# Sparse graph-attention layer: the adjacency cast spread over 13 attention steps in place of 14

### What does this kernel compute?

```python
mask = adj.astype(jnp.float32) + jnp.eye(n)
q, k, v = (h @ W.T + b for W, b in ((Wq, bq), (Wk, bk), (Wv, bv)))      # each as (n, 8, 32)
scores = jnp.einsum('nhd,mhd->hnm', q, k) / jnp.sqrt(32.)
scores = jnp.where(mask[None, :, :] == 0, -1e9, scores)
ctx = jnp.einsum('hnm,mhd->nhd', jax.nn.softmax(scores, axis=-1), v).reshape(n, 256)
h1 = layer_norm(h + ctx @ Wo.T + bo, ln1_g, ln1_b)
ff = jax.nn.relu(h1 @ W1.T + b1) @ W2.T + b2
return layer_norm(h1 + ff, ln2_g, ln2_b)
```

### Which lines change?

```diff
-    LISTED = (0, 7, 17)
+    LISTED = (0, 7, 16)
...
-    CASTS = (3, 3, 4, 3, 3, 3, 2, 3, 3, 2, 3, 3, 3, 2)
+    CASTS = (3, 3, 4, 3, 3, 3, 3, 3, 3, 3, 3, 3, 3)
```

### What did one profiled run look like?

The page is one execution under the profiler, slowest core; times in us unless marked ns, Lnnn a source line. Parts: engine busy times, 40 slices in busy tenths (PEclk is TensorE's granted clock), DMA queues, the critical chain, the costliest instruction groups (busy, mean ns, idle before and its releaser), DMA issues.

```text
span 667.6 us, 8453 instructions
## 1 busy us (share of the span) xinstructions
PE 513.3 (77%) x2354; PEld 390.6 (59%) x2354; DVE 480.8 (72%) x1150; ACT 319.8 (48%) x673; POOL 362.8 (54%) x389
## 2 busy tenths in 40 slices
PE   2899999806554379885969688999999776899990
PEld 1556655504332267663757567777787565787880
DVE  7565547639798978999849998999765979851112
ACT  1433443415664345764683431565655542646541
POOL 6412212157724558563774188788888888531123
PEclk9999999867856688897997888999999987999995
DMA  7999999999999656876882045445552354300001
GB/s 245 374 402 415 411 411 414 399 402 340 413 410 386 247 169 237 303 279 216 332 238 73 7 129 161 139 132 156 179 163 83 89 157 123 103 17 17 17 18 48
DMA packets 49136, 147.78 MB, mean 221 GB/s; under 512 B 13054, under 2 KB 24076, under 8 KB 40896
## 3 DMA queue, kind: packets, MB, share of 16 engines
q0 software_dynamic: 23792, 71.94, 32.1%
q1 hardware_dynamic: 25296, 75.26, 29.8%
HBM read 141.32 MB, written 20.97 MB: 243 GB/s over the span
## 4 chain that ended last, share of the span: by engine, by line
DVE 46%; PE 23%; DMA 10%; issue 9%; POOL 7%; ACT 3%; SPq 1%; POOLq 1%; DVEq 0%; ACTq 0%
DMA adj_i_sb<-in_adj 7%; DVE score L958 7%; DVE ring L957 7%; DVE ring L977 6%; PE bank L1258 5%; PE bank L1244 5%; DVE ring L981 4%; POOL ring L544 4%; PE bank L1135 3%; PE bank L1153 3%; PE bank L1183 2%; DVE words_left L802 2%; DMA ring<-rec_scratch,rec 1%; DVE words L806 1%; PE bank L1137 1%
## 5 line engine op out<-in xcount | busy, mean ns | idle before, releaser
L544 POOL DMA_INDIRECT ring<-rec_scratch,rec x172 | 207.2, 1205 | 52.2 <-issue 51.9
L604 ACT ACTIVATE adj_b_sb<-adj_i_sb 128x2048 bf16<-128x2048 int32 x64 | 121.9, 1906 | 94.2 <-DMA adj_i_sb<-in_adj 90.3
L1244 PE MATMUL bank<-h1T,w_sb 128*128 128x256 f32 x512 | 126.8, 401 | 13.8 <-ACT uT L678 13.8
L1258 PE MATMUL bank<-w_sb,uT 128*128 128x256 f32 x512 | 120.1, 389 | 3.5 <-ACT uT L678 3.4
L1244 PEld LDWEIGHTS bank<-h1T,w_sb 128*128 128x128 f32 x512 | 101.5, 203 | 32.0 <-issue 17.4
L1258 PEld LDWEIGHTS bank<-w_sb,uT 128*128 128x128 f32 x512 | 97.3, 195 | 18.8 <-ACT uT L678 6.1
L1153 PE MATMUL bank<-adj_b_sb,bit_diag 128*128 128x256 bf16 x512 | 78.7, 317 | 26.9 <-DVE adj_b_sb L793 21.6
L678 ACT ACTIVATE uT<-bank,cols 128x256 f32<-128x256 f32 x128 | 58.3, 474 | 73.4 <-PE bank L1244 73.3
L540 POOL DMA_INDIRECT ring<-rec_scratch,rec x32 | 50.2, 1568 | 66.3 <-issue 50.4
L1153 PEld LDWEIGHTS bank<-adj_b_sb,bit_diag 128*128 128x128 bf16 x512 | 56.9, 113 | 45.1 <-issue 23.9
L1135 PE MATMUL bank<-early,ring 128*128 128x512 f32 x128 | 63.8, 623 | 15.7 <-DMA early<-in_bv 11.7
(11 more groups left out here) (145 smaller groups left out, 706.6 us busy)
## 6 DMA issues: line engine op xcount, KB each, us to landing
adj_i_sb<-in_adj SPq DMA_DIRECT2D x64, 1024.0 KB, 9.4
rec_scratch<-y_sb POOLq DMA_DIRECT2D x12, 384.0 KB, 7.0
ring<-in_xT SPq DMA_DIRECT2D x32, 128.0 KB, 11.7
rec_scratch<-uT POOLq DMA_DIRECT2D x10, 384.0 KB, 8.1
rec_scratch<-ring POOLq DMA_DIRECT2D x10, 384.0 KB, 7.3
ring<-rec_scratch,rec POOLq DMA_INDIRECT x204, 5.0
rec_scratch<-in_x POOLq DMA_DIRECT2D x8, 384.0 KB, 9.3
w_sb<-in_w1T SPq DMA_DIRECT2D x1, 1024.0 KB, 12.1
```

The lines of the kernel that those rows point to most:

```text
L544: pool.indirect_dma_start(ring[:, u + 2 + i, :], None, kv_rows, bass.IndirectOffsetOnAxis(rec[:, s, i:i + 1], 0), bounds_check=2 * N - 1, ...
L604: nc.scalar.activation(adj_b_sb[:, i % BB, :], adj_i_sb[:, i % AB, :], ACT.Square, accum_out=row_sum[:, t, half:half + 1]).then_inc(adj_ca ...
L1244: ins = nc.tensor.matmul(ff1_ps_at(u, f), w1_sb[:, k, f * P:(f + 1) * P], h1T[:, k, :], start=k == 0, stop=k == KD - 1)
L1258: nc.tensor.matmul(ff2_bank(u, i)[:, 0:D], uT[:, f, i * P:(i + 1) * P], w2_sb[:, f, :], start=f == 0, stop=False)
```

### How fast was the old version?

| | |
|---|---|
| median of 3 runs | 668.24 us (666.99 to 669.42) |
| the profiled execution, its own time | 669.35 us |
| its span in the trace | 667.6 us |
| TensorE (PE) busy | 513.3 us, 77% |
| VectorE (DVE) busy | 480.8 us, 72% |
| GpSimd (POOL) busy | 362.8 us, 54% |
| ScalarE (ACT) busy | 319.8 us, 48% |
| chain that ended last | DVE 46%, PE 23%, DMA 10%, issue 9%, POOL 7%, ACT 3% |
| gathers at line 544 | 172, mean 1205 ns, idle before them 52.2 us, of which issue 51.9 us |

### Faster or slower?

The kernel needs nearly the same time, 0.49% more.

The changed kernel takes 671.21 us (median of 20 runs, 669.03 to 673.96) against 667.81 us before (median of 20 runs, 665.10 to 669.86): a ratio of 1.0049, with a 95% interval from 1.0035 to 1.0064. It is slower by about 3.3 us.

The account below looks back on a forecast made before the run. VectorE was taken to set the pace up to about 415 us, GpSimd's gathers to run almost back to back from 381 us, TensorE's feed-forward to end the kernel. 668.2 - 6 (list) + 1 (sort) = 663 us, range 659.5 to 668 us.

Parts of the forecast that it names:

- The step that failed: Start of step 13: step 13's list, moved to step 12, fills VectorE's idle time, so VectorE is about 6 us sooner from step 14.
- idle time of VectorE: At the start of step 13 VectorE idles for 7.10 us until ScalarE's third cast of step 12 is done.
- the wait for step 12's third cast stays where it is: Start of step 13: the wait does not move, because that cast follows the feed-forward's copies; no time was taken for it.
- VectorE setting the pace step after step: Up to about 415 us VectorE sets the kernel's pace, so the gain must come from it.
- The term for the sort: Ranking and turning in step 15 delays tile 14's ctx and tile 18's gathers; about 1 us taken off the gain.
- The way to a slower kernel: Last two halves load late by step 12, some 4 us each; cast slips 8 us, end near 671 us; chance of slower 0.11.
- The moved constant for the gathers' earliest step: LISTED does nothing: tile 20's gathers are held to step 17 by their place in the ring, not by the sort.
- The gathers that are issued back to back from tile 17 on: From 381 us GpSimd has no more idle time, so most of the some 6 us gained should reach the end.
- nothing was taken for the second bank of one more unit: LATE_UNIT, the first unit whose second tile has its own bank, was given no cost in the sum.

### Why was the prediction wrong?

**The main cause.** Besides the lists of the last steps, the change moves one in the middle, that of tiles 24 and 25, from step 10 to step 9. VectorE waits 3.79 us at the start of step 9 for step 8's third cast, which the list needs, and then does the list ahead of the sum that TensorE's step 10 begins with (tile 8's ctx, at 299.2 us against 291.3). TensorE's feed-forward, ScalarE's copies behind it and the third cast of step 10 come 11.1 us later, and VectorE waits 4.27 us for that cast at the start of step 11. Neither wait was there before. Moving that list alone, in the kernel before, cost as much as the whole change (670.8 us, 1.0053 of before, against 1.0049); leaving it in step 10, with the lists of the last steps and the sort moved as in the change, made the kernel faster than before (664.0 us, 0.9953). Both runs move the list together with the half that it needs, so what is shown is the price of the two.

**The step that failed.** The forecast was 663 us: that the list moved to step 12 fills idle time of VectorE ahead of a wait for step 12's third cast, and that "the wait for step 12's third cast stays where it is". It looked at the moved list of step 13 and left out that of step 10. The wait ended at 353.6 us and not at 345.5, since the delay of step 10's cast goes on through ScalarE and TensorE: ScalarE is 4.6 us late with the hidden layer's copies in step 11, TensorE waits 5.63 us for them and starts the feed-forward of step 12 some 7 us later, and the last cast comes 8 us later. The forecast also had VectorE setting the pace step after step. Already in the kernel before it did not do so around that idle time: from 330 to 345 us TensorE was busy for 15.00 of 15 us, in work that VectorE's own sum (tile 10's ctx, 328 us) had released. So the idle time that was to be filled was set by work that VectorE itself releases. With the list of step 10 left alone, the same reasoning held: tile 13's ctx came 4.2 us sooner, where 6 had been forecast, and the kernel took 664.0 us, 2.9 us under the kernel before run beside it, where 5 us had been forecast. From the forecast's -0.8% to the measured +0.5% are 1.3%; the run that left this list where it was won back 1.0% of them. The wait for the last cast was 4.4 us there, behind a fourth cast in step 12.

**The term for the sort was probably too small.** About 1 us was taken off for ranking and turning in step 15. They put tile 14's ctx 21.6 us behind tile 13's, 15.5 before, and tile 18's gathers lost 2.3 us against tile 17's. With the sort put back, and with it the unit whose second tile has its own bank, the kernel took 668.2 us, 1.0016 of before (0.9996 to 1.0035) in place of 1.0049, so the term is about 2.2 us, between 0.9 and 3.5 by that interval. In the traces the loss between tile 13's ctx and tile 31's was 1.7 us in the changed kernel and 0.6 us in the one with the list left in step 10, which has the same sort.

**The way to a slower kernel was right in its size by chance and wrong in its cause.** The forecast named loads that come too late, with the last cast 8 us later and an end near 671 us. The last cast was 8 us later and the kernel took 671.2 us, but in its trace no cast of these steps waits for a load; with the third casts put ahead of the second tile's copies, the last one started 18 us sooner and waited 0.21 us for its load.

**What held.** The moved constant for the gathers' earliest step did nothing: GpSimd's instructions stand in the same order. The gathers that are issued back to back from tile 17 on carry what is lost or won ahead of them to the end: in the changed kernel's trace each ctx from tile 21 on is 4.5 us later, although VectorE had caught up at tile 16 (424.4 us against 424.3). Part of the 4.5 us, 0.9 us, was there before step 7 already and belongs to that execution. The waits of VectorE in steps 8 to 13 were 12.9 us in sum before and 14.5 us after; by estimate, 1.6 us more of them and the sort's 2.2 us make 3.8 us, near the 3.3 us measured. So the waits that the list of step 10 brought about ate up what the change took from the others, and the sort's price came on top. That nothing was taken for the second bank of one more unit could not be judged by itself; it moved with the sort, and no run moved it alone.

The Trainium skill, on its page "Perfetto Trace Analysis", section "Optimization Strategy", advises to find the gaps of the engine in question, then what each gap waits for, and to make that start sooner. The traces agree: work put into a gap left the gaps as large as they were, while the change together with a sooner start of the casts that ended them was 1.05% faster than the kernel before (interval 0.63 to 1.46%), where the change alone was 0.49% slower.

### What carries over to other kernels?

Before work is moved into an engine's idle time, follow the wait that ends it back to where it starts: if its chain begins with an earlier output of the same engine, work moved ahead of that output pushes the wait along. List every step that a shifted table moves, not only those that the change is about, and where engines go round in a loop over steps, move the operation that the wait ends with before moving the work around it. An engine that has caught up later wins nothing if a saturated one (here the gathers) has been started late in between.

### What did the runs show of the hardware?

TensorE's clock has a part in the loop. In the changed kernel TensorE idled for 9.04 us before step 10 and then had a granted clock of 0.51, the lower of its two levels (1.2 GHz of 2.4), in which 16 matmuls of the packing took 3.62 us; in step 8 of the kernel before, at a granted clock of 1.00, 16 took 1.93 us. Stretches of the changed kernel, and of the kernel before from its step 10 on (length, busy us and instructions of TensorE, its weight loads, VectorE, ScalarE and GpSimd, granted clock, DMA share, GB/s):

```profile
299.50:305.40 5.90, 5.77 (x28) 4.22 (x29) 5.66 (x14) 5.05 (x9) 4.07 (x4) 0.51 0.37 108
...
324.90:334.60 9.70, 9.70 (x26) 7.07 (x27) 9.08 (x36) 2.48 (x6) 7.62 (x7) 0.60 0.97 385
```

```profile
292.00:305.00 13.00, 12.13 (x69) 10.16 (x67) 12.31 (x39) 8.52 (x19) 7.96 (x7) 1.00 0.74 253
...
312.40:319.00 6.60, 6.32 (x30) 4.38 (x31) 5.16 (x12) 4.96 (x8) 5.10 (x5) 0.55 0.37 119
```

Before, the same drop followed an idle time of 8.35 us too, but in step 11, behind which no third cast stood that VectorE had to wait for; the move of the list brought one to step 10. A second one came in step 11, after the 5.63 us in which TensorE waited for ScalarE: at a clock of 0.60, 16 matmuls of the feed-forward took 4.98 us, and 3.62 us in step 11 of the kernel before. It stands on the way to the last cast too. The Trainium skill, page "TensorE: Matmul & The Clock Gate", section "Part 1: The HAM clock gate", says that an idle TensorE falls to half its clock; the 0.51 agrees. Half of the 5.3 us from the first of these matmuls to the feed-forward's start, 2.6 us by estimate, is the clock's part of the 11.1 us by which step 10's cast was late.
